# LoRA, gate logits and three FFN output tiles on uncentred x, with the centring behind them

**Profiler page.** The page is one execution under the profiler, slowest core; times in us unless marked ns, Lnnn a source line. Parts: engine busy times, 40 slices in busy tenths (PEclk is TensorE's granted clock), DMA queues, the critical chain, the costliest instruction groups (busy, mean ns, idle before and its releaser), DMA issues.

```text
span 906.2 us, 15033 instructions; the slowest of 8 cores (894.5 to 906.2 us)
## 1 busy us (share of the span) xinstructions
PE 822.2 (91%) x5372; PEld 310.8 (34%) x5472; DVE 262.8 (29%) x316; ACT 611.9 (68%) x637; POOL 73.0 (8%) x141
## 2 busy tenths in 40 slices
PE   5864999599999999999999999999999999999886
PEld 2322433133333333333333333333333333344332
DVE  2029522300000012000013231322223120578664
ACT  4660158578888888888888888888888888312110
POOL 4350013000000000000000000000000000000000
PEclk9996899899999999999999999999999999999988
DMA  9999549485887877788789898954333452779991
GB/s 127 165 168 165 93 57 160 78 142 95 132 133 128 144 129 128 131 133 140 129 144 170 163 160 165 183 135 103 68 77 80 90 120 50 184 173 226 269 245 56
DMA packets 37734, 123.22 MB, mean 136 GB/s; under 512 B 3840, under 2 KB 4224, under 8 KB 29472
## 3 DMA queue, kind: packets, MB, share of 16 engines
q0 software_dynamic: 19536, 88.55, 61.0%
q1 hardware_dynamic: 18128, 33.71, 12.3%
HBM read 194.01 MB, written 16.78 MB: 233 GB/s over the span
## 4 chain that ended last, share of the span: by engine, by line
PE 76%; DMA 12%; DVE 4%; issue 3%; ACT 3%; POOL 1%; DVEq 0%; SPq 0%; ACTq 0%; POOLq 0%
PE arena L302 49%; PE arena L390 9%; PE arena L406 9%; DMA xb<-xT_own 4%; DMA xr<-xT_own 3%; DMA bwr<-bwl 3%; ACT pbuf L635 2%; PE arena L376 2%; PE arena L530 2%; PE arena L359 2%; PE arena L448 2%; PE arena L445 2%; DMA outT<-xr 1%; DVE f1b L649 1%; PE arena L498 0%
## 5 line engine op out<-in xcount | busy, mean ns | idle before, releaser
L635 ACT ACTIVATE pbuf<-arena 128x1024 bf16<-128x1024 f32 x512 | 492.5, 1022 | 95.4 <-PE arena L390 86.7
L302 PE MATMUL arena<-xb,bwr 128*128 128x512 bf16 x1959 | 490.3, 384 | 33.4 <-DVE f1a L649 10.9
L302 PEld LDWEIGHTS arena<-xb,bwr 128*128 128x128 bf16 x2048 | 179.3, 98 | 275.3 <-issue 104.3
L390 PE MATMUL arena<-q,ckv 6*128 6x512 bf16 x1024 | 105.6, 385 | 4.6 <-ACT pbuf L635 2.6
L406 PE MATMUL arena<-pbuf,kaug 128*32 128x512 bf16 x1024 | 102.3, 389 | 0.0
L649 DVE TENSOR_TENSOR f0b<-arena,rstd 128x512 f16<-128x512 f32 x28 | 19.4, 691 | 199.2 <-PE arena L302 199.2
L649 DVE TENSOR_TENSOR f1b<-arena,rstd 128x512 f16<-128x512 f32 x28 | 19.4, 691 | 187.0 <-PE arena L302 187.0
L390 PEld LDWEIGHTS arena<-q,ckv 6*128 6x128 bf16 x1024 | 27.9, 91 | 114.0 <-issue 113.9
L618 ACT ACTIVATE tbuf<-f1b 128x1024 f32<-128x1024 f16 x14 | 14.8, 1056 | 61.1 <-DVE xr L695 53.7
L247 POOL DMA_DIRECT2D bwr<-bwl x32 | 17.0, 534 | 455.6 <-PE arena L302 455.6
L580 ACT ACTIVATE xsq<-xst 128x1024 bf16<-128x1024 bf16 x32 | 32.8, 1056 | 27.0 <-DMA xst<-xT_oth 23.3
(11 more groups left out here) (106 smaller groups left out, 410.9 us busy)
## 6 DMA issues: line engine op xcount, KB each, us to landing
bwr<-bwl POOLq DMA_DIRECT2D x32, 1088.0 KB, 11.6
wor<-wol POOLq DMA_DIRECT2D x32, 1024.0 KB, 15.5
xr<-xT_own SPq DMA_DIRECT2D x32, 512.0 KB, 11.7
outT<-xr SPq DMA_DIRECT2D x32, 512.0 KB, 6.9
xb<-xT_own POOLq DMA_DIRECT2D x32, 256.0 KB, 12.6
xst<-xT_oth POOLq DMA_DIRECT2D x32, 256.0 KB, 7.9
la_b<-la POOLq DMA_DIRECT2D x4, 504.0 KB, 17.8
wvuz_b<-wvuz POOLq DMA_DIRECT2D x1, 256.0 KB, 9.4
```

What stands on the lines that cost most here:

```text
L302: return t.matmul(bank(k), w, x, start=(ki == 0), stop=(ki == NKI - 1), skip_group_check=True)
L390: mm = t.matmul(pair_bank(("s", u, j // 2), j % 2), ckv4[32 * j:32 * j + 6, kt * 128:(kt + 1) * 128], qslot(c, hf, i2)[32 * j:32 * j + 6, ...
L635: s.activation(pslot(u, half), bank(p, 2), AF.Exp).then_inc(a_exp, 1)
```

**Starting point.**

| what | value |
|---|---|
| median of three runs | 902.88 us |
| the profiled execution, its time | 907.76 us |
| its slowest core's span | 906.2 us |
| TensorE matmul busy | 822.2 us (91%) |
| ScalarE busy | 611.9 us (68%) |
| VectorE busy | 262.8 us (29%) |
| queue of x and weights (casting to bf16): moved, share of 16 engines | 88.55 MB, 61.0% |
| queue of residual and output: moved, share | 33.71 MB, 12.3% |

**Reference program.**

```python
xn = layernorm(x)                       # x: (4, 2048, 4096), no scale, no shift
Cq, Ckv = xn @ Wq_d, xn @ Wkv_d         # 12 and 4 latent columns
q = (Cq @ W_qk).reshape(b, s, 32, 4)
attn = softmax(q . Ckv / 2)             # 32 heads, all 2048 keys
s = (attn @ (Ckv @ Wv_u)) @ Wo + bo
logits = xn @ gate_W.T                  # 28 experts, top 2, softmax over the two
h = (xn @ lora_A.T) * gates * 2         # 28 experts of rank 8: 224 rows
g = silu(xn @ base_W.T + h @ lora_B)    # base_W: 4096 x 4096
out = x + s * g
```

**Patch.** LoRA, gate logits and units 0 and 1 are computed from raw x while x arrives, with the LoRA weights and the first weight tile sent in four pieces between the x tiles. Units 2 to 5 follow, on raw x too. The mean is taken out afterwards: TensorE sums the columns of each weight tile (with a matrix of ones), and VectorE subtracts mean times column sum from each raw result. Sums of x, latents and squares use 32-column matmuls into one bank, and the row of means or squares is spread over the partitions by a float32 matmul. The centring of x in place comes behind the raw units, one chunk after the other, and is needed from unit 6 on. The LoRA weights share memory with staging places 8 to 15 of the other half's x, of which there are now 16. Seven query projections and the other half's statistics move into the attention steps, of which the first 32 use own keys alone and the next 32 the other half's. 7 units instead of 4 lie ahead of the steps, 48 in them, 9 instead of 12 in the tail. FFN outputs of both chunks share one pool of slots.

```diff
-    XR, SQR = 12, 4
+    XR, SQR = 16, 4
     PR = 5
-    F1S = 26
     STEPS = 256
-    UA, UT = 4, 52
+    UA, UT = 7, 55
     def step(u):
+        if u < 32:
+            return 0, 0, u // 8, u % 8
+        if u < 64:
+            return 0, 0, (u - 32) // 8, 8 + u % 8
...
-    extra_at[6].append(("k", 0, 0))
+    B_STEP, L_STEP, K_STEP = (6, 8), 13, 23
+    for n in range(2):
+        extra_at[B_STEP[n]].append(("b", n, 0))
+    extra_at[K_STEP].append(("k", 0, 0))
+    for n in range(1, 8):
+        extra_at[8 * n - 3].append(("q", n, 0))
...
-    tail = [(UT, 20, NKI, [("d", 3, 0)]), (UT + 1, 0, 20, [("f", 0, 1)])]
-    for i, fs in ((1, ((1, 1),)), (2, ((2, 1), (3, 1))), (3, ((4, 1), (5, 1))), (4, ((6, 1), (7, 1))),
-                  (5, ((8, 1), (9, 1))), (6, ((10, 1), (11, 1))), (7, ((12, 1), (13, 0))), (8, ((13, 1), (14, 0))),
-                  (9, ((14, 1),)), (10, ((15, 0),)), (11, ((15, 1),))):
-        tail.append((UT + i, 20 if i == 1 else 0, NKI, [("f", n, c) for n, c in fs]))
+    tail = [(UT, 20, NKI, [("d", 3, 0)])]
+    for i, fs in ((1, ((0, 1), (1, 1))), (2, ((2, 1), (3, 1))), (3, ((4, 1), (5, 1), (6, 1))),
+                  (4, ((7, 1), (8, 1), (9, 1))), (5, ((10, 1), (11, 1), (12, 1))), (6, ((13, 0), (13, 1), (14, 0))),
+                  (7, ((14, 1), (15, 0))), (8, ((15, 1),))):
+        tail.append((UT + i, 0, NKI, [("f", n, c) for n, c in fs]))
...
+        la = xst[:, 8 * T:8 * T + KT * NLA]
...
+        def xo_load(g, o):
+            if o == 8:
+                g.wait_ge(p_rs, 1)
+            if o >= XR:
+                g.wait_ge(p_sto, o - XR + 1)
+            g.dma_start(out=ktile(xst, o % XR, T), in_=dxo.ap()[:, o * T:(o + 1) * T]).then_inc(d_xo[o % XR], 16)
...
+                if kt % 8 == 1:
+                    i = kt // 8
+                    w = KT // 4 * NLA
+                    g.dma_start(out=la[:, i * w:(i + 1) * w], in_=dla.ap()[:, i * w:(i + 1) * w]).then_inc(d_la[i], 16)
+                    bw_piece(g, 0, i)
...
+            for mo in (1, 2):
+                for i in range(4):
+                    bw_piece(g, mo, i)
...
+            for o in range(KT):
+                if o == 16:
+                    g.wait_ge(p_ffn, 4)
+                    for i in range(4):
+                        bw_piece(g, 3, i)
+                xo_load(g, o)
+            g.wait_ge(p_ffn, 6)
+            bw_load(g, 4)
...
+                if unit == UA and ki < KT:
+                    t.wait_ge(v_cen, KT + ki + 1)
...
+            if kind == "b":
+                pair_free(t, e)
+                row_spread(t, (24, 32)[n], 2 * (pair[e] % 3))
+            elif kind == "q":
+                pair_free(t, e)
+                for c in range(2):
+                    mm = t.matmul(pair_bank(e, c), wqkz[:, n * 128:(n + 1) * 128], ckv4[0:32, tok(c)], start=True, stop=True,
+                                  skip_group_check=True)
+                mm.then_inc(p_q, 1)
...
+        def stat_mms(t, x, sq, kt):
+            s0, s1 = kt == 0, kt == KT - 1
+            lw = ktile(latw, kt, 32)
+            for c in range(2):
+                t.matmul(bank(6)[64 * c:64 * c + 32, :], lw, x[:, tok(c)], start=s0, stop=s1, skip_group_check=True)
+                mm = t.matmul(bank(6)[64 * c + 32:64 * c + 64, :], onesd[:, 0:32], sq[:, tok(c)], start=s0, stop=s1,
+                              skip_group_check=True)
+            return mm
+        def row_spread(t, row, k):
+            for c in range(2):
+                mm = t.matmul(bank(k + c), id_f[:, row + 64 * c:row + 64 * c + 1].to_broadcast([128, 128]), st_f[:, :],
+                              start=True, stop=True, skip_group_check=True)
+            mm.then_inc(p_bc, 1)
...
+            elif kind == "c":
+                for kt in range(KT):
+                    mm = t.matmul(bank(5)[:, 0:8], bw_tile(n)[:, kt * 128:(kt + 1) * 128], ones8[:, :], start=(kt == 0),
+                                  stop=(kt == KT - 1), skip_group_check=True)
+                mm.then_inc(p_rs, 1)
...
+                if kt % 8 == 0:
+                    t.wait_ge(d_la[kt // 8], 16)
+                    t.wait_ge(d_bp[0][kt // 8], 16)
+                for c in range(2):
+                    t.matmul(bank(c)[0:NLA - N1], w[:, N1:NLA], x[:, tok(c)], start=s0, stop=s1, skip_group_check=True)
+                for c in range(2):
+                    t.matmul(bank(2 + c), w[:, 0:N1], x[:, tok(c)], start=s0, stop=s1, skip_group_check=True)
+                for c in range(2):
+                    ffn_mm(t, c, kt, (7, 4)[c])
+                t.wait_ge(a_sq, kt + 1)
+                mm = stat_mms(t, x, ktile(xsq, kt % SQR, T), kt)
+                mm.then_inc(p_st, 1)
...
+                t.matmul(bank(5)[:, 0:8], w[:, 0:N1], ones8[:, :], start=s0, stop=s1, skip_group_check=True)
+                t.matmul(bank(5)[0:NLA - N1, 8:16], w[:, N1:NLA], ones8[:, :], start=False, stop=s1, skip_group_check=True)
+                mm = t.matmul(bank(5)[:, 16:24], bw0[:, kt * 128:(kt + 1) * 128], ones8[:, :], start=False, stop=s1,
+                              skip_group_check=True)
+            mm.then_inc(p_rs, 1)
...
+            row_spread(t, 24, 5)
+            t.wait_ge(a_h, 1)
...
+                if kt == 8:
+                    t.wait_ge(a_mean, 1)
+                    row_spread(t, 32, 5)
+                ffn_mm(t, 2, kt, 0)
...
+                if o < 16:
+                    for kt in (2 * o, 2 * o + 1):
+                        if kt % 8 == 0:
+                            t.wait_ge(d_bp[2][kt // 8], 16)
+                        ffn_mm(t, 4, kt, 2)
+                        ffn_mm(t, 5, kt, 3).then_inc(p_raw, 1)
+                for e in small_at[o]:
+                    small_mms(t, e)
+                if o in (11, 16):
+                    t.wait_ge(v_hg, 4)
+                    for un, k in ((0, 7), (1, 4), (2, 0), (3, 1)) if o == 11 else ((4, 2), (5, 3)):
+                        ffn_mm(t, un, KT, k)
+                        ffn_mm(t, un, KT + 1, k).then_inc(p_ffn, 1)
+                if o >= 17:
+                    upto = -(-KT * (o - 16) // 15)
+                    for kt in range(done, upto):
+                        if kt == 0:
+                            t.wait_ge(v_f, 1)
+                        if kt % 8 == 0:
+                            t.wait_ge(d_bp[3][kt // 8], 16)
+                        t.wait_ge(v_cen, kt + 1)
+                        ffn_mm(t, 6, kt, 7)
...
+                oth_stats(t, o)
+            ffn_mm(t, 6, KT, 7)
+            ffn_mm(t, 6, KT + 1, 7).then_inc(p_ffn, 1)
...
+            def half_mean(b, k, mean):
+                s.wait_ge(p_bc, 2 * b + 1)
+                s.activation(mean[:, :], bank(k, 2), AF.Identity).then_inc(a_mean, 1)
+            def half_msq(b, mean):
+                s.wait_ge(a_mean, b + 1)
+                s.activation(var_f[:, :], mean[:, :], AF.Square).then_inc(a_msq, 1)
+            def half_rstd(b, out):
+                s.wait_ge(v_var, b + 1)
+                s.activation(var_f[:, :], var_f[:, :], AF.Ln).then_inc(a_ln, 1)
+                s.wait_ge(a_ln, b + 1)
+                s.activation(out[:, :], var_f[:, :], AF.Exp, scale=-0.5).then_inc(a_rstd, 1)
...
+            s.activation(st_f[:, :], bank(6), AF.Identity).then_inc(a_st, 1)
+            s.activation(h2_f[0:NLA - N1, :], bank(0, 2)[0:NLA - N1], AF.Identity).then_inc(a_h, 1)
+            half_mean(0, 5, mean_f)
+            half_msq(0, mean_f)
             s.activation(h1_f[:, :], bank(2, 2), AF.Identity).then_inc(a_h, 1)
-            s.activation(h2_f[0:N2, :], bank(0, 2)[0:N2], AF.Identity).then_inc(a_h, 1)
...
+        def centre(v, c, kt):
+            x = ktile(xb, kt, T)[:, tok(c)]
+            v.wait_ge(p_raw, kt + 1)
+            v.tensor_tensor(x, x, mean_f[:, tok(c)], ALU.subtract).then_inc(v_cen, 1)
...
+            def raw_out(mo, banks):
+                for c in range(2):
+                    un = 2 * mo + c
+                    v.wait_ge(p_ffn, un + 1)
+                    if un >= 2:
+                        v.wait_ge(v_f, un - 1)
+                    v.scalar_tensor_tensor(var_f[:, tok(c)], mean_f[:, tok(c)], ncl[:, 16 + 8 * mo:17 + 8 * mo],
+                                           bank(banks[c]), ALU.mult, ALU.add).then_inc(v_tmp, 1)
+                for c in range(2):
+                    un = 2 * mo + c
+                    v.wait_ge(v_tmp, 3 + un)
+                    v.tensor_tensor(fslot(mo, c), var_f[:, tok(c)], rstd[:, tok(c)], ALU.mult).then_inc(v_f, 1)
+            for kt in range(8, 12):
+                centre(v, 0, kt)
+            raw_out(0, (7, 4))
+            raw_out(1, (0, 1))
+            for kt in range(12, 16):
+                centre(v, 0, kt)
+            keys_rows(v, 0, bank(5))
+            for kt in range(16, 28):
+                centre(v, 0, kt)
+            raw_out(2, (2, 3))
+            for kt in range(28, KT):
+                centre(v, 0, kt)
+            for kt in range(KT):
+                centre(v, 1, kt)
```

(188 more changed lines are left out.)

302 lines of the change are left out of this document (108 added, 194 removed).

**After the run.** Change in run time: -0.44%.

The changed kernel takes 899.77 us (median of 12 runs) against 903.6 us before (12 runs): the ratio is 0.9956, with a 95% interval of 0.9943 to 0.9968, so it is about 4 us faster. Forecast were 878 us and a gain of 25 us. In some executions the cores of a die run longer at a lower granted clock; medians here are of all executions, ratios only of those without it. The time of the changed kernel's profiled execution is 899.03 us, its slowest core's span 897.5 us. The profiled execution of before (907.76 us) lay 4 us above the median of its kernel, so differences between the two traces come out somewhat larger than the 4 us.

What follows compares the result with a forecast made beforehand. Ahead of the steps, transfers and then chains between engines were taken to bound the kernel. Gains 17 + 2 at the start, minus 9 in the steps, plus 15 in the tail: 25 us off 902.9, so 878 us, range 866 to 892.

Steps and rivals of the forecast that it cites:

- the forecast 164: Start of the attention steps: near 164 us instead of 181, from 149 us of transfers plus about 15 us.
- I add about 15 us: Ahead of the steps: the new chain of column sums, spreads, gates and corrections delays their start about 15 us beyond 149.
- 149 us of transfers: Ahead of the steps: from near 80 us the queue brings 11.7 MB in 69 us at 171 GB/s, giving 149 us.
- 17 + 2: Start of the steps: 17 us gained by starting earlier, 2 us more for the low clock that followed the second hole.
- the prediction's strongest way to the other side: VectorE falls behind; steps start no earlier than 181 us, stall 15 us more, tail returns 10: 908 us; slower 0.08.
- The work moved into the steps: In the attention steps: seven query projections, two float32 spreads and waits on VectorE add 9 us.
- The tail's number: After the steps: three units fewer free 22.5 us of TensorE, of which 15 us were counted as gain.
- residual loads that crowd into fewer units: In the tail: 15.27 us of residual loads already in its chain, same final products in fewer units; 15 of 22.5 counted.

**Why the prediction was wrong.**

The main cause: the fourth weight tile stands in the transfer queue ahead of the last 16 tiles of the x of the sequence's other half and waits for units 0 to 3 (a unit is one output tile by 512 tokens), which wait for the gates. GpSimd, which issues the transfers, issued nothing from 97 to 135.57 us on the slowest core, and the queue moved 12 GB/s from 120 to 140 us. The attention steps, which stand behind the sums over that x in TensorE's program, began (first exponential) at 175.8 us in the middle instead of the forecast 164. With the weight tile sent behind tile 26 instead of tile 15 and nothing else changed, the queue moved 148 GB/s from 120 to 140 us, the steps began at 168.9 us, and the kernel took 889.95 us (0.9831 of the time before, against 0.9956), about 11 us less.

- The step that failed first is "I add about 15 us" to 149 us of transfers, for column sums, spreads, gates and corrections: it was 27. The transfers ahead of the steps, 11.7 MB in 69 us, were sized rightly as work. The prediction had seen that weight tile and x wait for units 0 to 3, but counted a short delay on top of a queue that keeps running. In fact the queue ran dry at about 119 us (83 GB/s in the window from 115 to 120 us on core 2, 0 in the next), stood until 135.6 us, and then had 16 x 256 KB + 1088 KB, 5.3 MB, still to move. At the 166 GB/s of the window from 165 to 170 us that is 32 us; it took 39, with the fifth weight tile on the way at the same time, and the last x tile came to ScalarE at 174.72 us. The gain at the start was 6.8 us in place of 17 + 2.
- That VectorE's centring of x (subtracting the mean in place) might hold the start was the prediction's strongest way to the other side. In the changed kernel it did not: with the second chunk's centring cut to 8 of 512 columns the kernel took 904.01 us, ratio 0.9978, and the start stayed between 173.9 and 183.4 us while VectorE was idle (0.94 us of work from 160 to 180 us on the last core). It is the next limit: with the weight tile sent later, TensorE waited 4.98 us for VectorE on one core, and with that centring cut as well the start came to 161.5 us and the ratio to 0.9777. That last run leaves work out, so no run reached the forecast start of 164 us with all the work done; moving the weight tile alone reached 168.9.
- The first 32 steps use own keys alone, so their scores do not need the other half's x; the order of TensorE's program puts them behind it. No run placed them earlier.
- The work moved into the steps was put at 9 us and cost 15.4 (steps 0 to 64), the second failing term. The prediction named as its parts seven query projections, two float32 spreads and waits on VectorE, which still centres the second chunk. The centring cost the steps nothing: with it cut, steps 0 to 64 took 158.0 us instead of 158.5. On core 5 there were 1.35 us behind ScalarE, 2.34 us behind VectorE's latents, and a clock at 0.50 from 207 to 212 us. With the other half's statistics on few columns steps 4 to 16 took 32.2 us instead of 38.8; with narrow projections 36.9, and steps 16 to 64 took 110.2 instead of 111.3. These two account for 6.6 + 3.0 of the 15 us, if they add. Most of the rest stands in step 15, which took 4.7 to 6.4 us even with narrow statistics, and 2.95 before: there VectorE's four writes of the latents (3.07 us) had kept their full width and TensorE waited 1.73 us behind them. No run narrowed these writes.
- The tail's number was near: three units fewer gave 17.0 us, forecast were 15 of a possible 22.5. The reason given, residual loads that crowd into fewer units, is not borne out. On the slowest core VectorE's last sum waited 12.4 us for residual loads before, and in the changed kernel its waits were 8.6 us in all, 5.7 of them for VectorE itself; one load of 13.64 us is still in the chain. No run tested the tail, so that its number was near is partly luck.
- The sum by traces is 6.8 - 15.4 - 0.3 + 17.0 = 8.1 us, the median core's span 7.1 us shorter, and the timed gain 4 us. The metric is the slowest core, and in the changed kernel the start differed by 9.3 us from core to core (172.9 to 182.2 us), before by 2.6 us; the prediction had no term for this.

**What to carry to other kernels.**

In a queue that issues in program order, look at each wait and ask what stands behind it: a transfer whose place comes free late holds up those whose places are free already. When work is moved into a hole, follow the places that it frees and the waits that it adds until the queue is shown to stay full, and price a stopped queue as its stop plus all that still has to come. Small chains between three engines that were moved into a dense stage cost more here than their matmuls: on each step count the bank that they hold and the in-order engine that they stop. And ask which steps need the late data at all: a step that only stands behind it in the program waits just as long.

**What the runs showed of the hardware.**

The stopped queue went with a wider spread between the cores of one execution. In the changed kernel the fourth weight tile was issued between 131.6 and 135.6 us on the eight cores, the last x tile came to ScalarE between 167.6 and 174.7 us, and the first exponential between 172.9 and 182.2 us; its median lay between 175.8 and 181.0 us in the four kernels that send that tile behind tile 15. With it behind tile 26, and x tiles issued as places come free, the first exponential came at 165.3 to 169.4 us. Why the spread grows is not shown.

The clock of TensorE fell to 0.50 of full speed, its lower level of 1.2 GHz, in the middle of dense work on core 5 of the changed kernel, from 207 to 212 us: after a window with 3.65 of 5 us busy and one wait of 1.35 us. With the other half's statistics on few columns it stayed at 1.00 on that core from 200 to 220 us, but on five other cores it fell in step 15 (0.71 on core 0 from 215 to 220 us). With narrow projections core 0 had a window with the same 3.65 of 5 us busy (210 to 215 us), and the clock stayed at 1.00 in it and in the next. The Trainium skill, "TensorE: Matmul & The Clock Gate", section "What's actually happening", says that activity releases the throttle and that the two levels are 1.2 and 2.4 GHz; the traces agree: on core 2 of the changed kernel the clock was 0.70 from 180 to 185 us, with TensorE busy for all 5.00 us, and 1.00 in the next 5 us. Seven FFN matmuls took 3.14 us after a wait of 4.98 us (weight tile sent later) and 1.67 us after one of 1.05 us (that and the narrow centring); but on core 2 of the changed kernel, where TensorE had been busy 2.81 of 5 us from 170 to 175 us, they took 3.14 us after a wait of 1.05 us too. The last wait alone does not tell the level.

A spread of one float32 row over 128 partitions by TensorE is not cheap: two matmuls of 512 columns show as four records and 1.98 us, at a clock of 1.00. Two bf16 matmuls of 512 columns, a query projection, took 0.59 us at that clock (core 5 with the other half's statistics narrow).
